# Low part before gate product on GpSimd, and the last pair's gates closed one step later

### What is the reference?

```python
_, hs = jax.lax.scan(lambda h, xw_t: (jnp.tanh(xw_t + h @ Wh),) * 2, h0, xw)   # 32 steps; hs becomes x
xn = xf * rsqrt(mean(xf * xf) + EPS) * norm_scale
vals, idx = jax.lax.top_k(xn @ wg + bg, 4)
gates = softmax(vals)                       # spread to gate_full, token x 16 experts
h = einsum('th,ehd->etd', xn, w1) + b1[:, None, :]
a = minimum(h[..., ::2], 7.0); b = clip(h[..., 1::2], -7.0, 7.0)
s = a * sigmoid(1.702 * a) * (b + 1.0)
y = einsum('eti,eih->eth', s, w2) + b2[:, None, :]
t = einsum('eth,te->th', y, gate_full)
out = x_in + (x + t)
```

### What does the change do?

GpSimd, in each slot, now issues the low parts (act_low) of that slot ahead of the gate product. VectorE closes the gates of the last pair (sum, denominator, inverse) after act of unit 14, not between its lin and its act. ScalarE scales these gates after the gelu of unit 15, not between its relu and its gelu.

```diff
@@ GpSimd
-                if v >= POOL_LAG and v - POOL_LAG not in DVE_PRODUCT:
-                    gate_product(v - POOL_LAG)
                 for u in SPLIT:
                     if split_slot(u) == v:
                         act_low(u)
+                if v >= POOL_LAG and v - POOL_LAG not in DVE_PRODUCT:
+                    gate_product(v - POOL_LAG)
@@ ScalarE
-                for q in range(1, NQ):
+                for q in range(1, NQ - 1):
                     if GATES[q] + 1 == u:
                         scale_gates(q)
...
                 for t in steps_at(u, 1):
                     tanh(t)
+                if u == GATES[NQ - 1] + 1:
+                    scale_gates(NQ - 1)
@@ VectorE
                 for q in at(GATES, v):
-                    close_gates(q)
+                    if q < NQ - 1:
+                        close_gates(q)
...
+                if v == GATES[NQ - 1]:
+                    close_gates(NQ - 1)
                 for q in at(GATES_T, v - 1):
```

### What does the profiler show before the change?

One profiled execution on the slowest core, in us unless ns is written; L12 is line 12 of the kernel. 1 busy time (PEld: TensorE's weight loads), 2 busy tenths in 40 slices (PEclk: granted clock), 3 DMA queues, 4 the chain that ended last, 5 costly groups with the idle time before them and its releaser, 6 DMA issues.

```text
span 100.9 us, 1849 instructions
## 1 busy us (share of the span) xinstructions
PE 95.8 (95%) x589; PEld 82.0 (81%) x590; DVE 73.0 (72%) x187; ACT 69.5 (69%) x158; POOL 73.1 (73%) x83
## 2 busy tenths in 40 slices
PE   6999999999999999999999899999999999999970
PEld 2666678799999899999999688888878888889750
DVE  0306699689599785995879987669796977969630
ACT  3335997989685956769388668668887898996000
POOL 6001239993769993499817999999999999899400
PEclk9999999999999999999999999999999999999999
DMA  2998960017920009950499004992100000000012
GB/s 53 237 328 282 408 236 0 6 47 302 375 120 0 6 7 226 387 223 7 133 340 351 15 4 121 305 365 95 48 7 0 6 0 0 0 0 0 6 52 52
DMA packets 5001, 12.99 MB, mean 129 GB/s; under 512 B 752, under 2 KB 1792, under 8 KB 4992
## 3 DMA queue, kind: packets, MB, share of 16 engines
q1 hardware_dynamic: 4672, 12.66, 36.4%
q10 hardware_dynamic: 320, 0.21, 0.8%
HBM read 12.28 MB, written 0.59 MB: 128 GB/s over the span
## 4 chain that ended last, share of the span: by engine, by line
PE 31%; POOL 30%; DVE 11%; issue 10%; DMA 7%; ACT 4%; POOLq 2%; SPq 2%; DVEq 0%
POOL actg L461 15%; POOL act_lo L470 10%; PE psA L913 8%; DMA w_sb<-in_w 7%; PE psB L913 7%; PE psY L957 5%; POOL w_lo L477 3%; DVE lin L792 2%; POOLq L86 2%; PE psM L969 2%; PE psY L858 2%; PE psR L858 2%; PE psY L969 2%; PE psM L874 1%; DVE act L810 1%
## 5 line engine op out<-in xcount | busy, mean ns | idle before, releaser
L792 DVE TENSOR_SCALAR lin<-psB,one_b1b 128x256 f32<-128x256 f32 (+1 forms) x48 | 25.9, 568 | 11.2 <-PE psB L913 10.9
L586 ACT ACTIVATE psA<-psA,lim_b1a 128x256 f32<-128x256 f32 (+1 forms) x48 | 23.9, 515 | 11.6 <-PE psA L913 11.6
L461 POOL TENSOR_TENSOR actg<-act,gate_cols 128x512 f32<-128x512 f32 x25 | 31.9, 1289 | 0.0
L598 ACT ACTIVATE psA<-psA,limit_col 128x512 f32<-128x512 f32 x32 | 21.1, 659 | 0.8
L810 DVE SCALAR_TENSOR_TENSOR act<-lin,psA 128x512 f32<-128x512 f32 x26 | 17.8, 686 | 1.7 <-ACT psA L598 0.6
L913 PE MATMUL psA<-xn_hi,w_hi 128*128 128x256 f32 (+1 forms) x48 | 18.0, 376 | 0.4 <-DVE act L810 0.3
L913 PE MATMUL psB<-xn_hi,w_hi 128*128 128x256 f32 (+1 forms) x48 | 15.8, 330 | 0.0
L470 POOL TENSOR_TENSOR act_lo<-actg,act_hi 128x512 fp32r<-128x512 f32 x12 | 15.4, 1300 | 0.4 <-ACT act_hi L550 0.4
L913 PE MATMUL psB<-xn_lo,w_hi 128*128 128x256 f32 (+1 forms) x48 | 15.3, 318 | 0.0
L913 PE MATMUL psB<-xn_hi,w_lo 128*128 128x256 f32 (+1 forms) x48 | 15.3, 318 | 0.0
L913 PE MATMUL psA<-xn_hi,w_lo 128*128 128x256 f32 (+1 forms) x48 | 15.3, 319 | 0.0
(11 more groups left out here) (112 smaller groups left out, 190.4 us busy)
## 6 DMA issues: line engine op xcount, KB each, us to landing
gate_cols<-gate_rows SPq DMA_DIRECT2D x16, 512.0 KB, 5.5
w_sb<-in_w SPq DMA_DIRECT2D x4, 512.0 KB, 7.5
w_sb<-in_w SPq DMA_DIRECT2D x4, 256.0 KB, 8.6
out<-yT SPq DMA_DIRECT2D x3, 128.0 KB, 1.7
wx_x_sb<-in_wx_x SPq DMA_DIRECT2D x1, 320.0 KB, 4.7
wx_x_sb<-in_wx_x SPq DMA_DIRECT2D x2, 128.0 KB, 2.6
small_h<-in_small ACTq DMA_DIRECT2D x1, 105.0 KB, 2.7
gate_rows<-gT SPq DMA_DIRECT2D x4, 16.0 KB, 1.5
```

Of the source, the lines that this page charges most:

```text
L461: nc.gpsimd.tensor_tensor(by_pair(actg[:, u % SUM_DEPTH, w]), by_pair(act[:, u % ACT_DEPTH, w]), gate_block(u, w), ALU.mult).then_inc(actg ...
L586: last = nc.scalar.activation(psA[u % 2][:, o], psA[u % 2][:, o], ACT.Relu, scale=-1.0, bias=lim_b1a[:, e0 + k:e0 + k + 1])
L598: nc.scalar.activation(psA[u % 2][:, 0:w], psA[u % 2][:, 0:w], ACT.Gelu_apprx_sigmoid, scale=-1.0, bias=limit_col[:, :]).then_inc(swish_do ...
L792: last = nc.vector.tensor_scalar(lin[:, v % 2, o], psB[v % 2][:, o], one_b1b[:, e0 + k:e0 + k + 1], LIMIT + 1.0, ALU.add, ALU.min)
```

### How fast was the old version?

| what | value |
|---|---|
| median of 3 runs | 103.24 us (103.24 to 103.46) |
| profiled execution: its own time, and its span | 102.98 us, span 100.9 us |
| busy share PE, DVE, ACT, POOL | 95%, 72%, 69%, 73% |
| relu of 512 columns (L586), gelu (L598) on ACT | 0.66, 0.66 us |
| act (L810), last products (L833, two pieces) on DVE | 0.69, 1.45 us |
| gate product (L461), low part (L470) on POOL: mean | 1.289, 1.300 us |
| chain's last pieces on PE: psM (L969), start and length | 95.96, 1.74 us |

### What was expected?

TensorE, nearly continuous at about 2.10 us a unit, waits only where another engine holds it up. Plus 1.3 us in the tail, less 0.6 us won ahead, gives about plus 0.7 us: 104.0 us, range 103.4 to 104.7 us.

### Faster or slower?

The edit cost 1.2% of the run time.

| what | before | after |
|---|---|---|
| median of 15 runs each | 103.46 us | 108.75 us |
| comparison | | 1.012 times as long, 95% interval 1.0093 to 1.0147 |
| profiled execution: its time, and its span | 102.98 us, 100.9 us | 104.51 us, 102.3 us |

Nine of the 15 executions after and three of the 15 before took 107.1 us or more; the comparison leaves them out, the others lie at 104.04 to 104.81 us after and at 102.87 to 104.11 us before, and no run settles whether the change makes the long ones more frequent. So the change costs about 1.2 us (1.0 to 1.5 us).

The account below looks back on a forecast made before the run.

Parts of the forecast that it names:

- two waits of TensorE: TensorE's 0.28 us wait for act of unit 14 and 0.30 us for unit 17's low part vanish, about 0.6 us won.
- the exception is slot 30: GpSimd, two low parts (units 25, 26) before unit 27's product: three operations end near 92.0; up to unit 25 products are punctual.
- plus 1.3 us in the tail: Kernel end after slot 30: TensorE's end slips to 98.4 to 98.5, against 97.7 before; the sum given is plus 1.3 us.
- less 0.6 us: Won ahead of the tail by removing TensorE's waits at units 14 and 17; leaves about plus 0.7 us.
- the path by way of relu, gelu, act and the last products of unit 31: ScalarE in order after unit 27's high part, then VectorE: ends near 96.3, against 94.95 before.
- the product of unit 29 slip to about 95.3: GpSimd's gate product of unit 29, behind slot 30's work, also ends later, at about 95.3.
- The other side: Tail slip swallowed by an earlier last high part or unit 27 product, whole 0.6 us won: 102.7 us; chance of faster 0.07.
- the tail's slip: Delay at the kernel's end from slot 30's new order, put at plus 1.3 us.

### Why was the prediction right about the slot and too low on its cost?

**The main cause.** In slot 30 GpSimd made two low parts (units 25 and 26) ahead of the gate product of unit 27, on which the high part of unit 27 on ScalarE waits, and on that the next low part. This opened waits of 0.41 and 0.74 us on GpSimd, which had none there, and delayed the product of unit 29, for which TensorE then waits. That order in slot 30 alone, in the kernel before, made it 1.0172 times as long (1.0088 to 1.0257), and its last addition came 1.60 us later, counted in the trace from the last GpSimd operation ahead of all that was changed; the whole change with only slot 30 in the old order took 0.9993 times the time before (0.9953 to 1.0033). Times below called "by the trace" are counted from that same operation, which the profiled execution after reached 0.41 us later than the one before.

**Right: two waits of TensorE go away.** The prediction gave 0.28 us at act of unit 14 and 0.30 us at the low part of unit 17, about 0.6 us together. Measured by the down product of unit 18: 0.54 us. Both waits are missing from the trace after. Act of unit 14 came 0.38 us sooner and not 0.55. Its wait was worth 0.21 us at the start of unit 17, since TensorE then waited for the low part of xn from GpSimd.

**Not said: what each is worth alone.** With only the gates' part, the kernel took 1.0004 times the time before (0.9964 to 1.0043): GpSimd, which was never idle there, made TensorE wait for the low parts of units 16 and 17 until the same moments as before.

**Right: the exception is slot 30.** The prediction said that the product of unit 27 ends near 92.0 us; it ended at 92.54, which is 92.13 without the 0.41 us that the profiled execution was already late. ScalarE's wait for it was 2.13 us.

**The step that failed: plus 1.3 us in the tail, less 0.6 us, so plus 0.7 us.** The 1.3 us is the term that was mis-sized. With slot 30 changed alone it measured 1.60 us by the trace, and the whole sum 1.03 us by the trace and about 1.2 us (1.0 to 1.5) by the timed runs. The prediction took the path by way of relu, gelu, act and the last products of unit 31. It had the product of unit 29 slip to about 95.3, and that was right (95.77, less the 0.41 us, is 95.36), but it counted from the products of unit 31, at 96.3. These ended at 96.40 (95.99 less 0.41), before TensorE had need of them: it waited for the product of unit 29 until 95.83 and then ran the six matmuls of units 29 to 31 in 1.56 us without a gap. Counted on from the prediction's own 95.3, with these 1.56 us and the 1.74 us of the other half, TensorE's last piece ends at 98.6, against 97.7 before, and the sum is plus 0.9 us. With the high part of unit 27 put behind the gelu of unit 31, act of unit 31 came 1.9 us and its products 0.15 us sooner; still the last addition was not sooner, and it moved by 0.19 us, to later, with the product of unit 29, which was 0.18 us longer. With slot 30 changed alone, the two waits of GpSimd, 0.80 and 0.74 us, give 1.54 of the 1.60 us.

**The range, 103.4 to 104.7 us, does not hold the median of 108.75 us.** Nine of the 15 executions after took 107.14 to 109.29 us, and the prediction, with three times of 103.24 to 103.46 us before it, put nothing for such. What makes them stays open. Of the other six, five lie inside the range and one, of 104.81, just above it.

**The other side did not come true.** It had the tail's slip swallowed, for 102.7 us. Even with the slip taken out, by slot 30 in the old order, the last addition was only 0.14 us sooner by the trace: GpSimd ran eight operations in a row up to the product of unit 29, so most of TensorE's lead of 0.54 us did not reach the end.

### What carries over to other kernels?

When two engines hand work back and forth (product, high part, low part), swap an order only after looking at every slot: here slots 21 to 29 took the swap without loss, and the one slot with two low parts and a product cost 1.60 us. Of an engine that runs without a pause, count the pauses that a new order opens: 0.80 and 0.74 us gave nearly the whole loss. The longest wait in the list (2.13 us of ScalarE) isn't by itself the path; look at what TensorE waited for last.

### What did the runs show of the hardware?

The last gate product on VectorE, 128x256 with both inputs in SBUF, took 0.41 us when GpSimd was not at work, and up to 1.50 us beside GpSimd's operations (with slot 30 in the old order). The groups of the last products, one line of the profile of each kernel, minimum, median and maximum in ns (the kernel before, the kernel after, the one with the high part behind gelu):

```profile
L833 DVE TENSOR_TENSOR actg<-act,gate_cols x2: 411/764/1116, 93.5 to 94.5; 128x256 f32<-128x256 f32 x2
```

```profile
L838 DVE TENSOR_TENSOR actg<-act,gate_cols x2: 411/611/811, 95.2 to 96.0; 128x256 f32<-128x256 f32 x2
```

```profile
L840 DVE TENSOR_TENSOR actg<-act,gate_cols x2: 1453/1470/1486, 92.6 to 94.0; 128x256 f32<-128x256 f32 x2
```

In the first two, one of the pair ran when GpSimd had ended its last operation; in the third both lay beside GpSimd, whose product of unit 29 also took 1.45 and not 1.27 us. GpSimd did not always pay: with slot 30 in the old order its product took 1.27 us beside the VectorE piece of 1.50 us. The Trainium skill, page "SBUF — State Buffer", section "Who interferes with whom", says that a VectorE instruction with two SBUF inputs contends with a GpSimd instruction that reads SBUF. The three lines agree with that.
